# A graph network's edge scatter: edges laid on 128 partitions instead of 125

**Profile.** How to read it: one execution, slowest core, us unless ns; L and a number is a source line. 1 busy time by engine, 2 the same in 40 slices (tenths; PEclk the granted TensorE clock), 3 DMA queues, 4 the chain that set the end, 5 groups by cost and what they waited for, 6 DMA issues and landing times. The chain is left out here.

```text
span 4736.8 us, 126897 instructions
## 1 busy us (share of the span) xinstructions
PE 3528.4 (74%) x30677; PEld 2901.4 (61%) x30678; DVE 3409.0 (72%) x11442; ACT 1313.8 (28%) x6395; POOL 3036.5 (64%) x3323
## 2 busy tenths in 40 slices
PE   0477104999995888854999699978999378886676
PEld 0011003777764555544999699978999267775675
DVE  9999303444443777769999799989999667766666
ACT  0000002333322444422222332223222122221564
POOL 2877774766641777743777577766777177774554
PEclk9999655555556555557999799989999655555788
DMA  6222222333330222231111211122111255555332
GB/s 174 42 44 44 47 44 57 78 74 74 73 40 22 53 53 52 53 44 38 52 52 52 49 52 52 52 44 58 52 52 53 46 155 155 154 153 104 91 97 70
DMA packets 317082, 325.55 MB, mean 69 GB/s; under 512 B 122274, under 2 KB 264525, under 8 KB 316887
## 3 DMA queue, kind: packets, MB, share of 16 engines
q0 software_dynamic: 105584, 203.98, 19.1%
q1 hardware_dynamic: 211428, 120.77, 9.4%
HBM read 252.62 MB, written 71.43 MB: 68 GB/s over the span
## 5 line engine op out<-in xcount | busy, mean ns | idle before, releaser
L766 POOL DMA_INDIRECT hop_gbuf<-table,hop_slot x1122 | 1072.7, 956 | 509.1 <-issue 281.9
L766 POOL DMA_INDIRECT layer_gbuf<-table,layer_slot x880 | 830.1, 943 | 499.8 <-issue 241.9
L1206 DVE TENSOR_TENSOR acc<-PS,acc 125x129 f32 (+3 forms) x2640 | 652.1, 286 | 404.3 <-PE PS L1035 224.4
L962 PE MATMUL PS<-held,hop_nodes 125*128 125x128 bf16 x14850 | 929.0, 220 | 0.5 <-DVE hop_nodes L1144 0.5
L962 PEld LDWEIGHTS PS<-held,hop_nodes 125*128 125x128 bf16 x14850 | 881.5, 98 | 10.5 <-DVE hop_nodes L1144 1.7
L318 POOL DMA_INDIRECT dst_rows<-places_rowbuf,places_placebuf x425 | 518.0, 1219 | 217.8 <-issue 217.8
L766 POOL DMA_INDIRECT scores_gbuf<-tab_kv,scores_slot x440 | 429.1, 975 | 226.2 <-issue 125.5
L1035 PE MATMUL PS<-layer_hm,layer_S 128*125 128x130 f32 (+1 forms) x1760 | 532.4, 457 | 38.3 <-DVE acc L1206 27.4
L852 ACT COPY hop_lt<-PS 96x256 bf16<-96x256 bf16 x660 | 242.8, 368 | 1017.5 <-PE PS L979 966.0
L1035 PE MATMUL PS<-hop_hm,hop_S 128*125 128x129 f32 x2640 | 451.0, 295 | 58.1 <-DVE acc L1206 50.7
L1144 DVE TENSOR_SCALAR hop_nodes<-lines,node_id 125x384 bf16 (+1 forms) x1650 | 474.8, 340 | 8.6 <-issue 5.0
(11 more groups left out here) (351 smaller groups left out, 6498.3 us busy)
## 6 DMA issues: line engine op xcount, KB each, us to landing
edge_v<-scores_gbuf SPq DMA_DIRECT2D x220, 128.0 KB, 2.6
attend_gbuf<-edge_v SPq DMA_DIRECT2D x220, 128.0 KB
hop_gbuf<-table,hop_slot POOLq DMA_INDIRECT x1122
dst_rows<-places_zeros SPq DMA_DIRECT2D x1, 14960.0 KB, 46.7
layer_rows<-dst_rows SPq DMA_DIRECT2D x220, 68.0 KB, 1.9
layer_gbuf<-table,layer_slot POOLq DMA_INDIRECT x880
scores_gbuf<-tab_kv,scores_slot POOLq DMA_INDIRECT x440
dst_rows<-places_rowbuf,places_placebuf POOLq DMA_INDIRECT x425, 2.9
```

The lines of the kernel that those rows point to most:

```text
L766: pool.indirect_dma_start(out=gbuf[:, p, k, :], out_offset=None, in_=table, in_offset=bass.IndirectOffsetOnAxis(ap=slot[:, p, k:k + 1], ax ...
L962: last = nc.tensor.matmul(local_at[:, b * P:(b + 1) * P], nodes[:, p, i, b * P:(b + 1) * P], held3[:, w0 + i, c, :], start=False, stop=(w0 ...
L1206: v.tensor_tensor(a, summed_at(p, WIDTH)[:, k, :], a, ALU.add).then_inc(added, 1)
```

**Timings so far.**

| what | value |
| --- | --- |
| median of 3 runs | 4745.51 us (4739.7 to 4746.4) |
| the profiled execution's own time | 4738.49 us |
| its span | 4736.8 us |
| mean granted clock of TensorE | 0.73 |
| busy: PE, DVE, ACT, POOL | 3528.4, 3409.0, 1313.8, 3036.5 us |
| scatters (line 318), share of POOL's busy time | 518.0 us |
| gathers (line 766), share of POOL's busy time | 1072.7 + 830.1 + 429.1 us |

**Reference program.**

```python
edge_index = jnp.stack([src, dst])
h = relu(layernorm(x))
# layer 0, with edge_pe = edge_attr_64
msg_in = jnp.concatenate([h[src], edge_pe], axis=-1)
messages = relu(msg_in @ W1 + b1) @ W2 + b2
aggregated = segment_sum(messages, dst, num_segments=3125)
...
```

**Change tried.** The edges are laid on 128 partitions: edge p * 415 + j on partition p, column j, and the 5 edges that are left over in column 415, on partitions 0 to 4. The other 123 lanes of that column are scattered to rows behind the end of `dst_rows`. That makes 416 scatters of 128 rows, in 26 chunks of 16, with halves of 8. Of the places by `dst`, those of the first 64 columns (`FIRST * RING`) are finished before the multiplications of the other 352 start; ScalarE needs only these for the first four chunks. The attributes of the first chunk are loaded ahead of the zeroing of `dst_rows` and of the weights. The first and the last chunk of SyncE and GpSimd are taken out of the loop.

```diff
-    EJ = E // WN
+    EL = E // P
+    REST = E - EL * P
+    EJ = EL + 1
...
-    dst_rows = nc.dram_tensor("dst_rows", (P * T, ROW), F32, kind="Internal").ap()
+    all_rows = nc.dram_tensor("dst_rows", (P * T + P, ROW), F32, kind="Internal").ap()
+    dst_rows = all_rows[0:P * T]
...
-            RING = 17
-            HALF = [(0, 9), (9, 8)]
+            RING = 16
+            HALF = [(0, 8), (8, 8)]
+            FIRST = 4
...
-            rowbuf = sb("rowbuf", [WN, RING, ROW])
+            rowbuf = sb("rowbuf", [P, RING, ROW])
...
                 def _(sp):
-                    sp.wait_ge(zero_ready, 1)
+                    sp.wait_ge(zero_ready, 3)
...
+                            sp.dma_start(rowbuf[:, lo:lo + n, 0:A], at[:, bass.ds(c * RING + lo, n), :]).then_inc(attr_in[h], 16)
+                            if rest:
+                                sp.dma_start(rowbuf[0:REST, lo + n, 0:A], attr[P * EL:E]).then_inc(attr_in[h], 16)
...
-                        move(sp, keys[:, i, :], a.rearrange("(p j) -> p j", p=WN), loaded)
-                    move(sp, wts[:, :], eweight.rearrange("(p j) -> p j", p=WN), loaded)
+                        sp.dma_start(keys[:, i, 0:EL], a[0:P * EL].rearrange("(p j) -> p j", p=P)).then_inc(loaded, 16)
+                        sp.dma_start(keys[0:REST, i, EL:EJ], a[P * EL:E].unsqueeze(1)).then_inc(loaded, 16)
+                    sp.dma_start(wts[:, 0:EL], eweight[0:P * EL].rearrange("(p j) -> p j", p=P)).then_inc(loaded, 16)
+                    sp.dma_start(wts[0:REST, EL:EJ], eweight[P * EL:E].unsqueeze(1)).then_inc(loaded, 16)
+                    load(0)
...
-                    load(0)
-                    with sp.Fori(1, CHUNKS) as c:
+                    with sp.Fori(1, CHUNKS - 1) as c:
                         load(c)
+                    load(CHUNKS - 1)
...
-                                    out=dst_rows, in_=rowbuf[:, j, :], in_offset=None,
+                                    out=all_rows, in_=rowbuf[:, j, :], in_offset=None,
...
-                    put(0)
-                    with act.Fori(1, CHUNKS) as c:
+                    for c in range(FIRST):
+                        put(c)
+                    act.wait_ge(placed, 2)
+                    with act.Fori(FIRST, CHUNKS) as c:
                         put(c)
...
+                    v.memset(keys[:, :, EL:EJ], -WN).then_inc(zero_ready, 1)
+                    v.memset(wts[:, EL:EJ], 0.0).then_inc(zero_ready, 1)
...
-                        for w in range(NW):
-                            last = v.scalar_tensor_tensor(out=cumw[:, w, :], in0=cumw[:, w, :], scalar=off[:, w:w + 1],
-                                                          in1=onehot[:, w, :], op0=ALU.add, op1=ALU.mult)
-                        link(last)
-                        link(v.tensor_reduce(acc_place, cumw.rearrange("p w j -> p j w"), AX.X, ALU.add))
...
+                        for j in ((slice(0, FIRST * RING), slice(FIRST * RING, EJ)) if k == 0 else (slice(0, EJ),)):
+                            for w in range(NW):
+                                last = v.scalar_tensor_tensor(out=cumw[:, w, j], in0=cumw[:, w, j], scalar=off[:, w:w + 1],
+                                                              in1=onehot[:, w, j], op0=ALU.add, op1=ALU.mult)
+                            link(last)
+                            link(v.tensor_reduce(acc_place[:, j], cumw[:, :, j].rearrange("p w j -> p j w"), AX.X, ALU.add))
...
+                            if j.stop == EJ:
+                                link(v.tensor_tensor(fix[:, EL:EJ], fix[:, EL:EJ], spill[:, 1:2], ALU.add))
...
                             dve.sem_inc(placed, 1)
```

More of the change, by code:

```diff
@@ L40, in program @@
     NQ = T // PART
-    assert N == NW * WN and E == EJ * WN and D == 128 and A == 64 and NW % 5 == 0
-    dst_rows = nc.dram_tensor("dst_rows", (P * T, ROW), F32, kind="Internal").ap()
+    assert N == NW * WN and 0 < REST < P and D == 128 and A == 64 and NW % 5 == 0
+    all_rows = nc.dram_tensor("dst_rows", (P * T + P, ROW), F32, kind="Internal").ap()
+    dst_rows = all_rows[0:P * T]
     win_tab = nc.dram_tensor("win_tab", (2, T), I32, kind="Internal").ap()
@@ L134, in program @@
         X = keep("X", [WN, NW, D])
-        H = keep("H", [WN, NW, D])
+        H_all = keep("H", [P, NW, D])
+        H = H_all[0:WN]
         acc = keep("acc", [WN, 2, NW * PITCH])
@@ L179, in program @@
             relpart = sb("relpart", [96, 2, D])
-            keys = sb("keys", [WN, 3, EJ], I32)
-            wts = sb("wts", [WN, EJ])
+            keys = sb("keys", [P, 3, EJ], I32)
+            wts = sb("wts", [P, EJ])
             ZT = 4
@@ L184, in program @@
             lower = sb("lower", [P, P])
-            wcol = sb("wcol", [WN, NW])
+            wcol = sb("wcol", [P, NW])
             TQ = T // 4
             tcol = sb("tcol", [TQ, 4])
-            onehot = sb("onehot", [WN, NW, EJ], BF16)
+            onehot = sb("onehot", [P, NW, EJ], BF16)
             cum_all = sb("cum", [P, NW * EJ])
-            cum = cum_all[0:WN, :]
+            cum = cum_all[:, :]
             cumw = cum[:, :].rearrange("p (w j) -> p w j", j=EJ)
[L192 to L196, removed]
+            kf = H_all[:, :, :].rearrange("p w d -> p (w d)")[:, 0:7 * EJ].rearrange("p (i j) -> p i j", i=7)
+            ki = sb("ki", [P, EJ], I32)
+            place = sb("place", [P, 2, EJ], I32)
+            small = sb("small", [P, 10, NW])
+            smalli = sb("smalli", [P, 2, NW], I32)
             wcmp = sb("wcmp", [TQ, 4, NW])
@@ L199, in program @@
             wvali = sb("wvali", [TQ, 2, 4], I32)
-            meta = sb("meta", [WN, EJ, 4])
-            codes = sb("codes", [WN, EJ, 4])
-            RING = 17
-            HALF = [(0, 9), (9, 8)]
+            meta = sb("meta", [P, EJ, 4])
+            codes = sb("codes", [P, EJ, 4])
+            RING = 16
+            HALF = [(0, 8), (8, 8)]
+            FIRST = 4
             CHUNKS = EJ // RING
             assert CHUNKS * RING == EJ and TQ <= P
-            rowbuf = sb("rowbuf", [WN, RING, ROW])
[L209 to L214, removed]
+            rowbuf = sb("rowbuf", [P, RING, ROW])
+            smallbuf = sb("smallbuf", [P, RING, 4])
+            placebuf = sb("placebuf", [P, RING], I32)
+            tiles_b = sb("tiles_b", [P, T], BF16)
+            zeros_b = zeros[:, :].bitcast(BF16)[:, 0:T]
+            iota_b = sb("iota_b", [P, P], BF16)
+            hi_b = sb("hi_b", [P, EJ], BF16)
             picked_ends = sb("picked_ends", [P, TURNS, NL])
             line = sb("line", [TURNS * NL, P], F16)
+            spill = sb("spill", [P, 2])
             SLOTS = HALF[0][1]
@@ L239, in _, with load @@
                 def _(sp):
-                    sp.wait_ge(zero_ready, 1)
-                    for i, a in enumerate((dst, src, etype)):
-                        move(sp, keys[:, i, :], a.rearrange("(p j) -> p j", p=WN), loaded)
-                    move(sp, wts[:, :], eweight.rearrange("(p j) -> p j", p=WN), loaded)
+                    sp.wait_ge(zero_ready, 3)
+                    at = attr[0:P * EL].rearrange("(p j) a -> p j a", p=P)
+                    def load(c):
+                        for h, (lo, n) in enumerate(HALF):
+                            if not isinstance(c, int) or c > 0:
+                                sp.wait_ge(scattered[h], c * (16 * n))
+                            rest = isinstance(c, int) and c * RING + lo + n == EJ
+                            n = n - 1 if rest else n
+                            sp.dma_start(rowbuf[:, lo:lo + n, 0:A], at[:, bass.ds(c * RING + lo, n), :]).then_inc(attr_in[h], 16)
+                            if rest:
+                                sp.dma_start(rowbuf[0:REST, lo + n, 0:A], attr[P * EL:E]).then_inc(attr_in[h], 16)
+                    for i, a in enumerate((dst, src, etype)):
+                        sp.dma_start(keys[:, i, 0:EL], a[0:P * EL].rearrange("(p j) -> p j", p=P)).then_inc(loaded, 16)
[3 more added lines that the diff above has]
+                    load(0)
                     z = zeros[:, :].unsqueeze(1).broadcast_to([P, T // ZT, ZT * ROW])
@@ L314, in send @@
                             pool.sem_inc(staged_seen, 1)
-                            pool.wait_ge(attr_in[h], c * 32 + 32)
+                            rest = isinstance(c, int) and c * RING + lo + n == EJ
+                            pool.wait_ge(attr_in[h], c * 16 + (32 if rest else 16))
                             pool.sem_inc(staged_seen, 1)
@@ L318, in send @@
                                 pool.indirect_dma_start(
-                                    out=dst_rows, in_=rowbuf[:, j, :], in_offset=None,
+                                    out=all_rows, in_=rowbuf[:, j, :], in_offset=None,
                                     out_offset=bass.IndirectOffsetOnAxis(ap=placebuf[:, j:j + 1], axis=0)
                                 ).then_inc(scattered[h], 16)
-                    with pool.Fori(0, CHUNKS) as c:
```

(42 more changed lines are left out.)

**Predicted.** Until 739 us the kernel was taken as bound by GpSimd issuing scatters. Start at 82, plus 518 for 416 scatters, plus 10 for the long one, ends the train at 610, 129 us earlier: 4617 us, range 4600 to 4728.

**Outcome.** The kernel now needs 1.6% less time.

The kernel after takes 4664.9 us (median of 4 runs, 4660.78 to 4673.87) against 4742.99 us: a ratio of 0.9838 (95% interval 0.9821 to 0.9855), 78 us less. The profiled execution, 4673.87 us, is the longest of the four, and that of before, 4738.49 us, is shorter than each of the four in the median of before.

What follows compares the result with a forecast made beforehand.

Steps and rivals of the forecast that it cites:

- Sign and mechanism: Whole kernel: faster, chance 0.92, because a shorter or earlier train of GpSimd scatters comes off the total.
- the sum: Scatter train: start at 82 us, 416 x 1.244 = 518 us, 10 for the long scatter, end at 610.
- the odd row count, and not the direction: Scatter train: 125-row scatters take 1.187 us against 0.944 for 128-row gathers because the row count is odd.
- the new duration: Each 128-row scatter: as long as a 128-row gather, 0.944 us, so 1.244 us pace; at the old 1.49, 4719 us.
- the first scatter would start near 82 us: Start of the train: 10 us sooner, places ready near 64 us but ScalarE busy with weights until 76.9, delayed about 4.
- half a ring of 8 scatters: Ring reloads in the train: if not hidden, 1 us at each of 50 refills, old pace: 4769 us; slower, chance 0.04.
- the gain of the stage comes off the total unchanged: After the train: the next stage starts once the last rows land, so ending 129 us earlier gives 4617 us.

**Why the prediction came out as it did.**

The change gained 78 us, 4742.99 to 4664.9; the prediction was 4617 us within 4600 to 4728. Sign and mechanism were right; the time was forecast 48 us too low, because the new train of scatters came out 26 us longer than the sum had it and a part of its gain was lost behind it.

**The main cause is the row count of a scatter.** GpSimd makes an indirect DMA of 128 rows in 0.971 us and one of 125 in 1.187, and the stage lasts as long as the train of scatters. With 125 of the 128 lanes sent, all else being the new kernel, a scatter took 1.187 us again and the kernel 4729.23 us: 64 of the 78 us are gone. One scatter of 125 lanes at the end of a train of 128-lane ones took 1.18 us behind neighbours of 0.97. The packets in the traces show how the count acts: 128 rows go out in 16 shares of 8 rows and 120 in 15 shares of 8, but 125 in 5 shares of 25, with 16 packets more for each scatter. The durations follow the size of a share: 0.971 and 0.994 us with 8 rows, 1.187 with 25. That GpSimd's time is spent on the longer shares is argued from these three counts; no view shows its inner work. The Trainium skill ("DMA: Bandwidth & Descriptors", section "Why a DMA increments its semaphore by 16 and not by 1") says that a transfer is shared by the largest number of engines up to 16 that divides the outer size on both its sides. By that rule the row counts give 16, 15 and 5, and the packets agree.

**That the odd row count, and not the direction, makes scatters dearer than gathers** was the step on which the forecast turned. The count it was. That it is odd is not what the packets point to, but that its rows fall into 5 shares and not 15 or 16; another odd count was not run. For the direction little is left: a scatter of 128 rows took 0.967 to 0.971 us, a gather of 128 rows 0.944 to 0.955. What the step mis-sized was the new duration. It was taken from the gathers, 0.944 us; it is 0.971, which over 416 scatters is 11 us. Beside a busy VectorE many scatters are longer still, 1.00 us in the mean where none takes more than 0.976 with VectorE idle; that is some 10 us more. The gaps between them come to 6 us more than 0.30 each, 4 of them in three pauses of 1.7 us, 112 scatters apart. So the train takes 554 us where 528 were forecast.

**That the first scatter would start near 82 us**, held by ScalarE's work on the weights rather than by the places, was right: 80.6. With the early start undone the stage ended 7.5 us later, close to the 10 us forecast. The kernel then took 4666.39 us, which the runs cannot tell from 4664.9. Two profiled executions with almost equal gathers, 2354.1 us with the early start (and one odd scatter at the end) and 2352.7 without it, have spans of 4658.8 and 4668.2. In that one pair the start comes through to the end; the medians of the two kernels, 4662.4 and 4666.39, are only 4 us apart.

**That half a ring of 8 scatters might be too short to hide the reload** did not come about: in the 78.4 us for which GpSimd waited for ScalarE, 77.5 are the first wait.

**That the gain of the stage comes off the total unchanged** is the step that failed. In the profiled executions the next stage began 99.9 us sooner, the kernel ended only 64.6 us sooner; by the medians 22 of the 99.9 us were lost, in this pair of executions 35. The untouched gathers cost GpSimd 2364.3 us instead of 2331.9. Across the kernels that were run, the three hops last longer where the gathers do (from the store ahead of the first hop to the first store behind the last one; the last column runs from the first store behind the changed stage to the end):

| scatters | gather, median | all gathers | three hops | later stages |
| --- | --- | --- | --- | --- |
| 125 rows, kernel before | 0.944 us | 2331.9 us | 1562.9 us | 3972.4 us |
| 125 rows, kernel before with the larger table | 0.944 | 2332.0 | 1560.7 | 3979.9 |
| 125 rows, new layout (edges missing) | 0.944 | 2331.6 | 1564.1 | 3985.4 |
| 120 rows, new layout (edges missing) | 0.945 | 2329.7 | 1564.6 | 4008.4 |
| 128 rows, early start undone | 0.952 | 2352.7 | 1575.4 | 3996.2 |
| 128 rows, the last with 125 | 0.952 | 2354.1 | 1578.7 | 3995.5 |
| 128 rows, 26 with 125 (edges missing) | 0.952 | 2354.5 | 1579.2 | 3992.0 |
| 128 rows, kernel after | 0.955 | 2364.3 | 1583.0 | 4007.6 |

So the gathers are longer, from the first to the last, in every kernel whose scatters have 128 rows, all of them or all but 26 at most, and it is not the place of the tables nor cured by odd scatters among the others. In the hops the loss follows them closely, 18.8 us in the gathers and 20.1 in the hops between before and after. Outside the hops it is not as clear: two kernels with equal gathers, the kernel before with and without the larger table, already differ by 7.5 us.

Why the gathers are longer is open. GpSimd as a whole is not slower: its multiplication in the attention takes 620 ns with gathers of 0.944 us, in the kernel before, and with gathers of 0.952. What the row count of the scatters has to do with gathers up to 3.6 ms behind them was not found. The step from 0.952 to 0.955 belongs to the one profiled execution of the kernel after, where that multiplication takes 622 ns and the scatters 0.971 us in place of 0.967.

A smaller loss is the 4 us more between the last scatter and the next stage. It goes with the pauses in the train: 7.5 us and three pauses in the four kernels whose scatters all, or all but one, have 128 or 120 rows, and 3.3 to 4.1 us and no pause in the four with 26 or more scatters of 125 rows. What makes both is open. It is not the moving of the rows: in the kernel after the last scatter's packets were done 0.85 us behind it.

**What to carry to other kernels.**

Where GpSimd issues indirect transfers back to back, the row count of one is worth trying before their number: here three rows more made each 0.22 us cheaper, and nine transfers fewer were the small part. The size of the packets in a trace shows into how many shares a count is split. Read the price from a transfer of the wanted shape, and where there is only one in the other direction, allow for a few per cent. And look at the later stages too: where the same engine is busy most of the time there, as GpSimd in the hops (1072.7 of 1562.9 us), some 10 ns on each of its instructions can take back a part of a gain, here between a fifth and a third.

**What the runs showed of the hardware.**

- GpSimd makes an indirect scatter of 128 rows in 0.967 to 0.971 us, of 120 in 0.994 and of 125 in 1.187, the last with 16 packets more than the other two.
- The rows of a scatter go out in 16 shares of 8 with 128 rows, 15 of 8 with 120 and 5 of 25 with 125.
- Gathers of 128 rows took 0.944 to 0.945 us in all kernels with scatters of 120 or 125 rows throughout and 0.952 to 0.955 in all with mostly 128.
- Trains of 128-row or 120-row scatters pause for 1.7 to 1.8 us after every 112; with 26 or more scatters of 125 rows there is no pause.
- In each train one scatter between 9.3 and 11.1 us long appears, the 29th to the 45th; what it is stays open.
